# Centring of the quantized activation moved from VectorE to ScalarE, and weight preparation moved ahead of the W1 loads

## What was changed

The subtraction of 160 becomes a ScalarE activation directly behind `xqm`. GpSimd issues the first six staging loads ahead of the eight W1 loads; the fourth to sixth of them wait for the first to third finished ternary chunk. VectorE prepares chunks 0 to 2, and the sums of 3 and 4, at the beginning of pass -1 instead of its end, and the other chunks one step earlier than before in passes 0 and 1.

```diff
@@ GpSimd
+            for k in range(6):
+                wf_load(k)
             for ic in range(KC):
                 w1_load(ic)
-            for k in range(KC):
+            for k in range(6, KC):
                 wf_load(k)
@@ ScalarE, pass c, u = c - 1
                     ac.activation(xqm[:], psXH[:], AF.Identity, scale=inv[u % 2][:],
                                   bias=c160s[:], _inc=(sRND, u + 1))
+                    if u >= 1:
+                        ac.wait_ge(sTXQa[(u - 1) % 2], 16 * ((u - 1) // 2 + 1))
+                    ac.activation(xqbf[:], xqm[:], AF.Identity, bias=nc160s[:], _inc=(sXQB, u + 1))
@@ VectorE
             for c in range(-4, nt + 4):
+                if c == -1:
+                    prep_pre([0]); prep_pre([1]); prep_cp([0]); prep_pre([2]); prep_cp([1])
+                    prep_pre([3]); prep_cp([2]); prep_pre([4])
                 if c == 0:
-                    prep_cp([2]); prep_pre([4]); prep_cp([3]); prep_pre([5]); prep_cp([4]); prep_pre([6])
+                    prep_cp([3]); prep_pre([5]); prep_cp([4]); prep_pre([6]); prep_cp([5])
                 if c == 1:
-                    prep_cp([5]); prep_pre([7]); prep_cp([6]); prep_cp([7])
+                    prep_pre([7]); prep_cp([6]); prep_cp([7])
...
-                uq = c - 1
-                if 0 <= uq < nt:
-                    dv.wait_ge(sRND, uq + 1)
-                    if uq >= 1:
-                        dv.wait_ge(sTXQa[(uq - 1) % 2], 16 * ((uq - 1) // 2 + 1))
-                    dv.tensor_single_scalar(xqbf[:], xqm[:], -160.0, ALU.add, _inc=(sXQB, uq + 1))
...
-                if c == -1:
-                    prep_pre([0]); prep_pre([1]); prep_cp([0]); prep_pre([2]); prep_cp([1]); prep_pre([3])
```

## The computation

```python
def reference(x, W1, b1, W2, b2, W3, b3, A, weight):      # x: 2 x 16384 x 1024, f32
    xn = layernorm(x)
    B = xn @ W2 + b2                                       # N = 16
    C = xn @ W3 + b3
    delta = softplus(xn @ W1 + b1)                         # W1: 1024 x 1024
    # y[l,d] = sum_n C[l,n] * xn[l,d] * delta[l,d] * B[l,n]
    s = xn * delta * (B * C).sum(-1, keepdims=True)
    # ffn: Hadamard transform, 4-bit activations, ternary weights
    xh = xn @ H                                            # H: 1024 x 1024 Hadamard / 32
    scale = clip(max(abs(xh), axis=-1), 1e-5) / 7
    xq = clip(round(xh / scale), -8, 7) * scale
    sw = clip(mean(abs(weight), axis=1), 1e-5)
    wq = where(weight/sw > .5, 1, where(weight/sw < -.5, -1, 0)) * sw
    return x + s * silu(xq @ wq.T)
```

## Baseline

| | before |
|---|---|
| time, median of 3 runs | 566.62 us (565.75 to 567.68) |
| the profiled execution's own time | 567.15 us |
| its span, slowest core (core 5) | 565.6 us (all cores: 558.4 to 565.6) |
| busy: PE, DVE, ACT, POOL | 64%, 62%, 54%, 57% |
| chain that ended last, by engine | ACT 31%, DVE 28%, PE 18%, issue 10%, DMA 6%, POOL 5% |
| DVE `xqb` x32 | 62.6 us busy, mean 1955 ns |
| ACT `xqm` x32, ACT `xnb` x32 | mean 1204 ns, 1241 ns |
| POOL `t4b` x32: idle just before it | 107.7 us, ended by DVE `t3b` |
| granted TensorE clock, core 5 | 0.859 |

### One profiled run, no edit

How to read it: one execution, slowest core, us unless ns; L and a number is a source line. 1 busy time by engine, 2 the same in 40 slices (tenths; PEclk the granted TensorE clock), 3 DMA queues, 4 the chain that set the end, 5 groups by cost and what they waited for, 6 DMA issues and landing times.

```text
span 565.6 us, 7224 instructions; the slowest of 8 cores (558.4 to 565.6 us)
## 1 busy us (share of the span) xinstructions
PE 364.6 (64%) x1696; PEld 152.6 (27%) x1696; DVE 352.6 (62%) x632; ACT 307.2 (54%) x361; POOL 323.0 (57%) x215
## 2 busy tenths in 40 slices
PE   0032255988778878778788888887877888873400
PEld 0011122433323323333333333333333333321100
DVE  1428884556677777778776777777767765566120
ACT  1602224667666666666666666666666655454320
POOL 5000340135666666666666666666666666665873
PEclk9996576998998898998988878889889888878655
DMA  7992312534444444444444444444444332122010
GB/s 136 236 252 75 111 20 23 113 85 107 117 112 115 108 114 117 96 112 118 103 111 114 111 108 113 124 100 112 113 110 110 74 104 75 56 57 74 37 74 37
DMA packets 80973, 57.78 MB, mean 102 GB/s; under 512 B 70435, under 2 KB 70564, under 8 KB 80932
## 3 DMA queue, kind: packets, MB, share of 16 engines
q1 hardware_dynamic: 72916, 34.19, 27.5%
q0 software_dynamic: 8016, 23.14, 13.3%
HBM read 25.93 MB, written 16.78 MB: 76 GB/s over the span
## 4 chain that ended last, share of the span: by engine, by line
ACT 31%; DVE 28%; PE 18%; issue 10%; DMA 6%; POOL 5%; DVEq 1%; ACTq 1%; SPq 1%; POOLq 0%
DVE xqb L33 10%; ACT esb L33 8%; PE psO L289 6%; DVE o3s L33 6%; PE psO L290 6%; ACT l L33 5%; ACT s L33 5%; ACT xqm L33 4%; ACT xnb L33 4%; ACT del L33 3%; DMA xnT<-xnb 3%; DVE tbf L33 3%; DMA xb<-x 2%; DVE absum L33 2%; POOL t4b L33 2%
## 5 line engine op out<-in xcount | busy, mean ns | idle before, releaser
L289 PE MATMUL psO<-ternT,xqT 128*128 128x512 bf16 x256 | 110.3, 431 | 41.8 <-ACT s L33 41.1
L33 POOL TENSOR_TENSOR t4b<-t3b,o3s 128x1024 f32<-128x1024 f32 x32 | 75.2, 2351 | 107.7 <-DVE t3b L33 107.7
L290 PE MATMUL psO<-ternT,xqT 128*128 128x512 bf16 x256 | 109.9, 429 | 0.0
L33 ACT ACTIVATE esb<-psO,nsa 128x1024 f32<-128x1024 f32 x32 | 35.6, 1114 | 134.2 <-DVE o3s L33 134.2
L268 PE MATMUL psZ<-W1c,xnT 128*128 128x512 bf16 x256 | 100.3, 392 | 0.5 <-DVE bcw L33 0.5
L269 PE MATMUL psZ<-W1c,xnT 128*128 128x512 bf16 x256 | 99.8, 390 | 0.0
L312 PE MATMUL psXH<-Hs,uT 128*128 128x512 bf16 x128 | 57.4, 448 | 43.4 <-ACT xqm L33 31.8
L33 POOL TENSOR_TENSOR ob<-xb,t4b 128x1024 f32<-128x1024 f32 x32 | 75.3, 2352 | 4.6
L33 DVE TENSOR_SCALAR xqb<-xqm 128x1024 bf16<-128x1024 bf16 x32 | 62.6, 1955 | 22.4 <-ACT xqm L33 20.7
L33 POOL TENSOR_TENSOR t1b<-del,s 128x1024 f32<-128x1024 bf16 x32 | 68.4, 2138 | 7.9 <-ACT s L33 4.1
L33 POOL TENSOR_TENSOR uT<-xnT 128x512 bf16<-128x512 bf16 x32 | 37.2, 1163 | 37.0 <-DMA xnT<-xnb 36.1
(11 more groups left out here) (53 smaller groups left out, 525.5 us busy)
## 6 DMA issues: line engine op xcount, KB each, us to landing
xb<-x SPq DMA_DIRECT2D x32, 512.0 KB, 4.1
out<-ob POOLq DMA_DIRECT2D x32, 512.0 KB, 4.6
wfst<-wf POOLq DMA_DIRECT2D x8, 512.0 KB, 4.1
W1c<-w POOLq DMA_DIRECT2D x8, 256.0 KB, 18.5
Hs<-hpk SPq DMA_DIRECT2D x1, 512.0 KB
xnT<-xnb SPq DMA_TRANSPOSE x32, 5.0
xqT<-xqb SPq DMA_TRANSPOSE x32, 3.1
W23s<-w POOLq DMA_DIRECT2D x1, 64.0 KB, 3.4
```

The source lines that it names most:

```text
L33: inst = fn(*a, **kw)
L289: pe.matmul(ps[:, 0:512], lh, ternT[:, ic * DM:ic * DM + 512], start=(ic == 0), stop=(ic == KC - 1))
L290: last = pe.matmul(ps[:, 512:1024], lh, ternT[:, ic * DM + 512:(ic + 1) * DM], start=(ic == 0), stop=(ic == KC - 1))
```

## On the chip

The edit saved 4.7% of the run time.

| | before | after |
|---|---|---|
| time, median | 566.9 us | 540.32 us (539.22 to 541.38) |
| ratio | | 0.9531, 95% interval 0.9514 to 0.9547 |
| span of the slowest core | 565.6 us | 539.8 us |
| busy DVE, ACT, POOL | 352.6, 307.2, 323.0 us | 305.5, 344.0, 324.5 us |
| POOL idle just before `t4b` | 107.7 us | 69.4 us |

A forecast was written before the change was run, and what follows sets the result against it. ScalarE's and GpSimd's loops together held 14.17 us a tile; afterwards GpSimd with `t3b` would limit at 12.5 us. 566.6 - 46 (29 tiles x 1.6) + 5 for the start = 526 us, range 512 to 545 us.

The forecast's parts named there:

- Three sizes: In the sum: 1.6 us saved per steady tile, about 29 such tiles, and about +5 us net at the start.
- Two loops hold that pace together: Steady stretch before: ScalarE waiting for `xqb` and `o3s`, and GpSimd waiting for `t3b`, together set 14.17 us a tile.
- ScalarE's round after the change: Steady tile: ScalarE's loop becomes 10.3 + 1.3 = 11.6 us, below GpSimd's 12.5 us.
- `xqb` is 2.32 us of VectorE's work: Steady tile: the change takes 2.32 us of `xqb` off VectorE and puts about 1.2 us on ScalarE.
- The gain of a tile: GpSimd's loop loses `t3b`'s delay behind `t1b`, 1.7 us less 0.1 of latency: 14.17 - 1.6 = 12.5 us.
- a lag of 0.1 us: GpSimd's loop: latency left between `t1b` and `t3b` after the change, taken off the 1.7 us delay.
- The number of tiles: About 29 steady tiles gain 1.6 us each, 46 us saved.
- The cost of the start: Start: pass 0's layernorm work some 8 us later, pass 1 gives 3 us back; net about +5 us.
- The step that I named: Start: W1 goes out only after the third chunk, near 39 us; first `bcw` moves from 38 to about 58 us.
- The 3 us that pass 1 gives back: Start: pass 1 has one chunk step less, 3 us.
- The other side, 587 us: `t3b` stays late behind `bcw`, GpSimd's sequence doesn't shorten, start costs 20 us: 587 us; slower by over 0.3%, chance 0.05.

## Review

### Why the prediction was right, and which terms were off

I forecast 526 us (512 to 545); the kernel took 540.32 us against 566.9, so the gain was 26.6 us where 41 were forecast. Direction and mechanism held: the gain comes from `t3b` no longer starting late behind GpSimd's `t1b`. Three sizes did not hold, and all three made the forecast too low.

**The main cause.** Taking `xqb` out of VectorE's queue gives the gain, because there it waited for GpSimd's `t1b` and held up `o3s` and `t3b`. With that move alone the kernel took 529.54 us against 566.66, ratio 0.9346. GpSimd's sequence of a tile is uT and vT (sum and difference of the halves of the transposed xn, for the Hadamard product), `t1b`, then a wait for VectorE's `t3b`, then `t4b`, `ob` and the issue of the output store. Before, VectorE made `xqb` and `o3s` ahead of `t3b`, and `t3b` started 1.72 us after the end of `t1b`. With the move it starts 0.25 us after it. The steady tile fell by the same 1.47 us, from 14.17 to 12.70 us. In both kernels a tile is 12.45 us plus this lag, and before, the lag itself hung on the end of `t1b`. That GpSimd set the pace was tested: with its last addition (2.35 us) also left out, the time fell on to 499.62 us, and a tile to 9.96 us plus a lag that had grown to 1.74 us or more.

**"Two loops hold that pace together" was half right.** ScalarE did stand in a closed round with `xqb` and `o3s`, but 1.9 of the 2.3 us of `xqb` in it were the wait for `t1b`. My estimate from these rows for ScalarE's round without that wait is 14.17 - 1.9 = 12.3 us, below GpSimd's 12.70. So GpSimd was the limit before the change already, and not only behind it. ScalarE's round after the change, forecast at 11.6 us, is 12.70 - 1.32 = 11.4 us.

**"`xqb` is 2.32 us of VectorE's work" was wrong, though the sum did not depend on it.** The instruction is 0.43 us long when GpSimd is idle. In the steady stretch it began just after `t1b` had begun (297.07 against 296.97 us) and ended 0.28 us after `t1b`'s end: most of its 2.3 us was a wait. With the same subtraction at the same place on VectorE, but in a form that also sums its output, it took 1.22 us in every tile, beside `t1b` or not, and the kernel took 550.95 us against 566.4 (ratio 0.9742). A form almost three times as long alone was 15.5 us faster. This agrees with the Trainium skill, "SBUF — State Buffer", section "Who interferes with whom": a VectorE instruction in a 2-port mode (one that uses the port pair which VectorE shares with GpSimd) and a GpSimd instruction exclude each other for their whole length, and `tensor_scalar` can enter such a mode when its operands allow it, but not in the form that writes its accumulator. No run shows the ports themselves; the rows show who waits for whom.

Of the 37 us that the move gave, at least 15 us belong to the end of this wait. They are no upper bound, since the summing form also made the instruction 0.9 us longer in front of `o3s` and `t3b`. In one late tile of the kernel before, the fast form came just ahead of `t1b`: it took 0.43 us, and `t3b` followed `t1b` after 0.24 us. By my estimate a steady tile would show the same, since `xqb` and `o3s` without the wait end some 0.3 us ahead of `t1b`. So the wait alone can account for the whole lag. A kernel with the fast form on VectorE and no wait in any tile was not run.

**The gain of a tile was 1.6 us in the sum; it measured 1.47.** I left a lag of 0.1 us between `t1b` and `t3b`, for which no row stood; it is 0.25 us.

**The number of tiles was 29; it should have been 26.** The last five intervals before already took mostly 10.1 us, since GpSimd has no uT and vT to make there, and `t3b` does not stand behind `xqb`. They gained 1.6 us together, nearly all of it in the one interval where `xqb` had fallen into `t1b` (11.55 us). 26 times 1.47 would be 38.2 us; 35.1 us came between the first and the 27th `t4b`, because two early tiles gained nothing. In them TensorE's small product, xn with W2 and W3, was late. VectorE copies it out (`bcw`) and makes B * C of it (`prod`, 128x16). So `prod` fell into `t1b` and ended only with it, and `t3b` again started 1.74 us late.

**The cost of the start was 5 us in the sum; it measured 9 to 11.** With the reordered preparation alone the kernel took 575.93 us, 9 us more than before, with the steady tile unchanged. The first `t4b` moved from 132.2 to 143.17 us in the changed kernel. The step that I named was the right one: W1 was issued at 39.71 us, behind three loads that wait for finished chunks, and the first `bcw` came at 61.01 us, where I had said 58. What I sized too small is what follows. VectorE's fourth chunk was stopped until 68.70 us, 6.08 us, because TensorE first made its delayed product of tile 0 before it transposed the first chunk. The prediction named this wait and put no price on it. The last chunk of pass 0 took another 1.4 us more than the others, in steps that now lay beside GpSimd's first uT and vT. So the layernorm work of pass 0 came 14 us later and not 8. The 3 us that pass 1 gives back came as forecast: its layernorm work was 11 us later. With W1 issued ahead of the waiting loads, and nothing else changed, the kernel took 529.63 us, which returns 10.7 us. So W1's place in GpSimd's queue was the cause, and not VectorE's new order.

**The other side, 587 us, did not come.** It needed `t3b` still late behind `bcw` in every tile. That happened in the two early tiles just named, and cost about 1.5 us in each. In the steady tiles `bcw` and `prod` are done before `t1b` starts, and VectorE waits 2.19 us for `t1b` ahead of `t3b`. The start lost 11 us, not 20.

**What I would have missed in another variant.** With `xqb` kept on VectorE but put behind `t3b` the kernel took 568.0 us (ratio 1.0035), though `xqb` was down to 0.43 us. `xqb` also starts the transposition (3.10 us) that the ternary product waits for. Started later, it made the product, the small product behind it and `bcw` late, so in most tiles `prod` fell into `t1b`, took for instance 1.36 us instead of 0.17, and `t3b` again lagged by 1.75 us: 12.45 + 1.75 = 14.20 us for a tile. That the late transposition was the reason is read from the rows and was not isolated. The move to ScalarE avoids both: `xqb` leaves VectorE's queue and yet stands directly behind `xqm`.

Not settled: why TensorE's small product was late in just those two early tiles, and why the sixth interval is 0.3 us longer than its neighbours before (14.47) as after (12.99).

### What to carry to other kernels

When a fast VectorE instruction shows several times its usual length, compare its start and end with GpSimd's row before calling it work: look for the same instruction where GpSimd is idle, and consider another engine, or a slower form that does not wait. To find the engine that sets the pace, look for a sum that stays the same while one lag varies: here a tile was 12.45 us plus the lag of `t3b` in every kernel with GpSimd's work unchanged. Then ask what the lag hangs on. A load that waits for computed data stops everything issued behind it on its queue, so put unconditional loads that TensorE needs first ahead of it. Before moving an instruction later in its engine's order, follow what it starts, for a later start can push the next small instruction into the same wait.

### What the runs showed of the hardware

- Beside GpSimd's `t1b` the fast form of the bf16 subtraction showed up to 2.33 us against 0.43 us alone; GpSimd's `t1b` kept 2.14 us throughout. The form that also sums its output took 1.22 us, plus 0.08 us for reading the sum, with or without GpSimd.
- The fast form waited for GpSimd's other instructions too: started inside a uT of the kernel before, `xqb` took 0.92 us and ended 0.28 us after uT; in the kernel with only the preparation reordered it ended 0.29 us after a vT and 0.28 us after an `ob`.
- Even VectorE instructions on one or sixteen columns wait so. `prod`, 128x16 with two inputs, takes 0.17 us alone, and between 200 and 470 us it averaged 0.94 us in the kernel after, up to 2.10. With `xqb` behind `t3b`, `cc`, 128x1, averaged 2.09 us in the same stretch, where it fell into `ob`. The Trainium skill, "SBUF — State Buffer", section "Who interferes with whom", says that a VectorE instruction with two SBUF inputs contends with a GpSimd instruction that reads SBUF; these rows agree.
- ScalarE did the same subtraction, bf16 to bf16, in 1.15 us, in all 32 tiles, whatever GpSimd did.
